# Sorting the edges of a graph network: the second layer of the edge MLP one group late, tile by tile between the counts

## The diff under test

PE: the second layer of group n - 1 is computed in group n, one tile of it behind each of the eight counts (`mix`); the two small matmuls on the flags of spilled edges (`prefixes`) stand behind tile 0, ahead of the second half of the first layer, instead of behind tile 1. DVE: bias and cutoff of group g - 1 (`products`) are applied while the places of group g are made, between the flags and the row numbers of group g, and it is they that now tell POOL to store group g - 1. The one-hot tiles wait for the counts of the group whose buffer they take, and no longer for its second layer. The last group is mixed and multiplied behind the loops.

```diff
@@ tensor @@
                         if j == 0:
+                            if first != 0:
+                                prefixes(n)
                             hidden_layer(1)
-                        if j == 1 and first != 0:
-                            prefixes(n)
-                        if j == H:
-                            pe.wait_ge(silu, 2 * n + 2)
-                        if j >= H:
-                            for t in (2 * (j - H), 2 * (j - H) + 1):
-                                last = nc.tensor.matmul(ps_m[u][0:ST, t * D:(t + 1) * D],
-                                                        hidden[u][:, t * ST:(t + 1) * ST], w2[:], start=True,
-                                                        stop=True, skip_group_check=True)
-                    last.then_inc(mixed, 1)
+                        if first != 0:
+                            mix(n - 1, 1 - u, first, j)
+
+                def mix(m, u, first, t):
+
+                    if t == 0:
+                        pe.wait_ge(silu, 2 * m + 2)
+                        if first is None:
+                            pe.wait_ge(rows_ready, m - 1)
+                    last = nc.tensor.matmul(ps_m[u][0:ST, t * D:(t + 1) * D], hidden[u][:, t * ST:(t + 1) * ST], w2[:],
+                                            start=True, stop=True, skip_group_check=True)
+                    if t == G - 1:
+                        last.then_inc(mixed, 1)
...
                 prefixes(NG)
+                for t in range(G):
+                    mix(NG - 1, (NG - 1) % 2, None, t)
@@ vector @@
-                def group_hots(g, it, u, first):
-                    g_is_0 = isinstance(g, int) and g == 0
+                def group_hots(g, it, u):
                     dve.wait_ge(loaded[u], 64 * it + 64)
-                    if not first:
-                        dve.wait_ge(mixed, g - 1)
-                    dve.tensor_copy(grp[u][:, :, 0:8], tbl[:, bass.ds(g * G, G), :]).then_inc(step, 1)
-                    dve.wait_ge(step, 1 if g_is_0 else STEPS * g - (STEPS - 2))
+                    if not isinstance(g, int) or g >= 2:
+                        dve.wait_ge(counted, g * G - G)
+                    dve.tensor_copy(grp[u][:, :, 0:8], tbl[:, bass.ds(g * G, G), :]).then_inc(grp_made, 1)
+                    dve.wait_ge(grp_made, g + 1)
...
+                def products(m, u):
+
+                    dve.wait_ge(mixed, m + 1)
+                    dve.tensor_tensor(biased[:], ps_m[u][0:ST, :].rearrange("p (g d) -> p g d", g=G),
+                                      b2[:, 2:3, :].to_broadcast([ST, G, D]), ALU.add).then_inc(bias_added, 1)
+                    dve.wait_ge(bias_added, m + 1)
+                    dve.tensor_tensor(rows[u][:, :, 0:D], biased[:], rows[u][:, :, W:W + 1].to_broadcast([ST, G, D]),
+                                      ALU.mult).then_inc(rows_ready, 1)
...
                     nxt(dve.scalar_tensor_tensor(slot_row[:], rank[:], float(NB), grp[u][:, :, 9], ALU.mult, ALU.add))
-                    dve.wait_ge(mixed, g + 1)
+                    if not isinstance(g, int) or g >= 1:
+                        products(g - 1, 1 - u)
                     dve.wait_ge(stored[u], 16 * G * it)
-                    nxt(dve.tensor_tensor(biased[:], ps_m[u][0:ST, :].rearrange("p (g d) -> p g d", g=G),
-                                          b2[:, 2:3, :].to_broadcast([ST, G, D]), ALU.add))
-                    dve.tensor_tensor(rows[u][:, :, 0:D], biased[:], grp[u][:, :, 2:3].to_broadcast([ST, G, D]), ALU.mult)
-                    dve.tensor_copy(rows[u][:, :, D:ROW], grp[u][:, :, 0:6])
+                    nxt(dve.tensor_copy(rows[u][:, :, D:ROW], grp[u][:, :, 0:6]))
                     dve.wait_ge(prefixed, g + 1)
...
-                    dve.tensor_tensor(row_at[u][:], spill_row[:], slot_row[:], ALU.add).then_inc(rows_ready, 1)
-                    assert k[0] == STEPS - 1
+                    dve.tensor_tensor(row_at[u][:], spill_row[:], slot_row[:], ALU.add)
+                    assert k[0] == STEPS
...
-                places(NG - 1, NG // 2 - 1, 1, 0)
+                places(NG - 1, NG // 2 - 1, 1)
+                products(NG - 1, 1)
```

More of the change, by code:

```diff
@@ L292, in sort_edges @@
         const_in, made = sem("const_in"), sem("made")
+        grp_made, bias_added = sem("grp_made"), sem("bias_added")
         loaded = [sem(f"loaded{u}") for u in two]
@@ L455, in _, with link @@
                 dve.tensor_copy(before[:], tri[:])
-                def group_hots(g, it, u, first):
-                    g_is_0 = isinstance(g, int) and g == 0
+                def link(ins, value):
+                    ins.then_inc(step, 1)
+                    dve.wait_ge(step, value)
+                STEPS = 11
+                def group_hots(g, it, u):
                     dve.wait_ge(loaded[u], 64 * it + 64)
-                    if not first:
-                        dve.wait_ge(mixed, g - 1)
-                    dve.tensor_copy(grp[u][:, :, 0:8], tbl[:, bass.ds(g * G, G), :]).then_inc(step, 1)
-                    dve.wait_ge(step, 1 if g_is_0 else STEPS * g - (STEPS - 2))
+                    if not isinstance(g, int) or g >= 2:
+                        dve.wait_ge(counted, g * G - G)
+                    dve.tensor_copy(grp[u][:, :, 0:8], tbl[:, bass.ds(g * G, G), :]).then_inc(grp_made, 1)
+                    dve.wait_ge(grp_made, g + 1)
                     dve.scalar_tensor_tensor(grp[u][:, :, 8], grp[u][:, :, 6], float(NB), grp[u][:, :, 7],
@@ L472, in group_hots, with places @@
                                       ALU.is_equal).then_inc(hots, 1)
[L474 to L483, removed]
+                def products(m, u):
[5 more added lines that the diff above has]
+                                      ALU.mult).then_inc(rows_ready, 1)
+                def places(g, it, u):
+                    at = STEPS * g
                     k = [0]
@@ L517, in places @@
                     nxt(dve.tensor_tensor(spill_row[:], spill_row[:], spills[:], ALU.mult))
-                    dve.tensor_tensor(row_at[u][:], spill_row[:], slot_row[:], ALU.add).then_inc(rows_ready, 1)
-                    assert k[0] == STEPS - 1
-                group_hots(0, 0, 0, True)
-                group_hots(1, 0, 1, True)
-                places(0, 0, 0, 1)
-                with dve.Fori(1, NG // 2) as it:
[L525 to L528, removed]
-                places(NG - 1, NG // 2 - 1, 1, 0)
+                    dve.tensor_tensor(row_at[u][:], spill_row[:], slot_row[:], ALU.add)
+                    assert k[0] == STEPS
+                group_hots(0, 0, 0)
+                group_hots(1, 0, 1)
+                places(0, 0, 0)
+                with dve.Fori(1, NG // 2) as it:
+                    group_hots(2 * it, it, 0)
+                    places(2 * it - 1, it - 1, 1)
+                    group_hots(2 * it + 1, it, 1)
+                    places(2 * it, it, 0)
+                places(NG - 1, NG // 2 - 1, 1)
+                products(NG - 1, 1)
                 at = STEPS * NG
```

## The computation

```python
w_ij = _mlp2(edge_feats, W_rad1, b_rad1, W_rad2, b_rad2)          # silu(x @ W1 + b1) @ W2 + b2
w_ij = w_ij + _mlp2(chi_scalar, W_sph1, b_sph1, W_sph2, b_sph2)
q_i = (node_feats @ Wq).reshape(-1, H, HD)[receivers]
k_j = (node_feats @ Wk).reshape(-1, H, HD)[senders]
alpha = (q_i * w_ij * k_j).sum(axis=-1) / jnp.sqrt(jnp.float32(HD))
alpha = alpha * cutoffs[:, None]
v_j = (node_feats @ Wv)[senders].reshape(-1, H, HD)
out = jax.ops.segment_sum(alpha[..., None] * v_j, receivers, num_segments=node_feats.shape[0]) / AVG_NUM_NEIGHBORS
...
x = _layernorm(x + _L0_gnn_ref(x, edge_attr_8, edge_attr_16, edge_weight, ..., src, dst), axis=-1)
x = _layernorm(x + _L1_gnn_ref(x, edge_index, edge_weight), axis=-1)
x = _layernorm(x + _L2_gnn_ref(x, edge_index, ...), axis=-1)
x = _layernorm(x + _L3_gnn_ref(x, edge_index, ...), axis=-1)
```

## Baseline

| what | value |
|---|---|
| median of three runs | 7663.79 us (7656.80 to 7670.18) |
| the profiled execution: its time, its span | 7655.89 us, 7654.2 us |
| busy share of the span: PE, DVE, ACT, POOL | 88%, 75%, 58%, 32% |
| busy in 1000 to 1118.5 us (ten groups of the sort): PE, DVE, ACT, POOL | 111.0, 85.2, 27.7, 81.1 us |
| granted TensorE clock in that stretch | 1.00 |
| DMA share in that stretch | 0.26 |

### One profiled run, no edit

One profiled execution on the slowest core, in us unless ns is written; L12 is line 12 of the kernel. 1 busy time (PEld: TensorE's weight loads), 2 busy tenths in 40 slices (PEclk: granted clock), 3 DMA queues, 4 the chain that ended last, 5 costly groups with the idle time before them and its releaser, 6 DMA issues. The chain is left out here.

```text
span 7654.2 us, 276919 instructions
## 1 busy us (share of the span) xinstructions
PE 6730.0 (88%) x98547; PEld 5733.0 (75%) x98572; DVE 5770.3 (75%) x16581; ACT 4434.2 (58%) x13728; POOL 2476.3 (32%) x2927
## 2 busy tenths in 40 slices
PE   2699999999999899999994898898995999998888
PEld 1355555555555699999994898898895998998888
DVE  5477777777777699898996799798897766766546
ACT  0122222222222599999994898898994666665545
POOL 0466666666666555454552000000000000000000
PEclk9999999999999999999997999999997999998889
DMA  9522222222222477777775888888894776764645
GB/s 390 186 63 63 63 64 65 63 63 63 63 63 64 131 232 230 227 229 225 231 232 160 294 330 302 303 327 292 319 339 165 205 206 202 203 193 133 185 147 158
DMA packets 629315, 1430.33 MB, mean 187 GB/s; under 512 B 248490, under 2 KB 281073, under 8 KB 625201
## 3 DMA queue, kind: packets, MB, share of 16 engines
q1 hardware_dynamic: 542629, 1234.12, 51.1%
q0 software_dynamic: 71904, 92.78, 4.2%
q10 hardware_dynamic: 14232, 96.26, 3.3%
HBM read 989.29 MB, written 436.68 MB: 186 GB/s over the span
## 5 line engine op out<-in xcount | busy, mean ns | idle before, releaser
L358 POOL DMA_INDIRECT sorted_rows<-sort_rows,sort_row_at x1568 | 1591.3, 1015 | 812.1 <-issue 536.8
L1619 ACT ACTIVATE smooth_msg<-smooth_ps_a,smooth_w_rows 128x64 f32<-128x64 f32 x6000 | 1360.3, 528 | 166.2 <-PE smooth_ps_a L1716 154.2
L389 ACT ACTIVATE sort_count<-sort_ps_c 50x50 bf16<-50x50 f32 x1568 | 324.9, 207 | 1807.0 <-PE sort_ps_c L421 1711.2
L1390 ACT ACTIVATE poly_cast<-poly_mat 128x1536 bf16<-128x1536 uint8 x500 | 714.5, 1475 | 440.8 <-PE poly_ps L1411 366.0
L431 PE MATMUL sort_ps_m<-sort_w,sort_hidden 128*128 128x64 f32 x3136 | 876.8, 434 | 0.0
L410 PE MATMUL sort_ps_h<-sort_attrs,sort_w 24*128 24x512 f32 x784 | 811.8, 1136 | 37.8 <-DMA sort_attrs<-in_attr_t 37.8
L1738 PE MATMUL smooth_ps_s<-smooth_msg,smooth_hot 128*128 128x64 bf16 x7500 | 773.9, 195 | 47.6 <-DVE smooth_last_part L1860 35.2
L417 PEld LDWEIGHTS sort_ps_r<-sort_count,sort_hot_dt 50*128 50x128 bf16 x1568 | 157.7, 101 | 869.6 <-issue 601.3
L1738 PE MATMUL smooth_ps_s<-smooth_rest,smooth_hot 128*128 128x64 bf16 x7500 | 769.3, 194 | 19.6 <-issue 19.6
L1738 PE MATMUL smooth_ps_s<-smooth_last_part,smooth_hot 128*128 128x64 bf16 x7500 | 769.2, 194 | 12.0 <-issue 12.0
L431 PEld LDWEIGHTS sort_ps_m<-sort_w,sort_hidden 128*128 128x128 f32 x3136 | 729.4, 324 | 40.3
(11 more groups left out here) (340 smaller groups left out, 16308.8 us busy)
## 6 DMA issues: line engine op xcount, KB each, us to landing
poly_mat<-counts_t SPq DMA_DIRECT2D x500, 400.0 KB, 3.6
smooth_src<-src_rows SPq DMA_DIRECT2D x150, 960.0 KB, 5.2
smooth_hot<-hot_rows SPq DMA_DIRECT2D x150, 960.0 KB, 7.1
smooth_src<-src_rows SPq DMA_DIRECT2D x150, 640.0 KB, 6.1
smooth_hot<-hot_rows SPq DMA_DIRECT2D x150, 640.0 KB, 7.3
graph_edges<-sorted_rows SPq DMA_DIRECT2D x125, 700.0 KB
hot_rows<-graph_hot SPq DMA_DIRECT2D x125, 640.0 KB, 3.4
src_rows<-graph_hot_t SPq DMA_DIRECT2D x125, 640.0 KB, 3.5
```

What stands on the lines that cost most here:

```text
L358: pool.indirect_dma_start(out=sorted_rows, out_offset=bass.IndirectOffsetOnAxis(row_at[u][:, j:j + 1], 0), in_=rows[u][:, j, :], in_offset ...
L1390: act.activation(cast[u][h][:, DVE_S:HR, :], mat[u][h][:, DVE_S:HR, :], ACT.Copy)\
L1619: last = act.activation(at[:, i, :], ps_a[g % 2][:, i * D:(i + 1) * D], ACT.Copy, scale=w_rows[u][:, c * CHUNK + i:c * CHUNK + i + 1])
```

## Timing with the edit

Run time went up by 0.77%.

The changed kernel takes 7726.61 us (7715.19 to 7732.87), the kernel before 7666.45 us in the same comparison: a ratio of 1.0077, 95% interval 1.0066 to 1.0088. It is 60 us slower, where 96 us less were forecast.

A forecast was written before the change was run, and what follows sets the result against it. PE bounded the sort at 11.85 us per group; afterwards a two-group ring would, at 11.35 us. 0.5 us times 196 is about 98 us less, some 5 us back behind the loops: 7570 us, range 7515 to 7655 us.

The forecast's parts named there:

- 96 us less: Whole kernel: about 98 us less in the sort, some 5 us more for the round behind the loops, 7570 us.
- PE as the limit before: Sort before the change: PE sets the pace at 11.85 us per group; DVE waits about 2.46 us for it.
- PE falls to 11.1 us per group: Sort after the change: PE's own time per group drops from 11.85 us; alone setting the pace, about 7520 us.
- cover PE's waits for ACT's copy of the counts: PE's counts: one 0.53 us tile behind each hides the copy; bare steps had lost about 0.37 us each.
- The ring: Product, stores, landing, DVE's round over two groups: 11.3 + 9.4 us and landing, 22.7 us, 11.35 us per group.
- the landing: Stores landing before the same buffer's six columns are written, two groups on: about 2 us assumed, no row.
- over 3 us the kernel would be slower: Strongest way to slower: a longer landing takes the ring past 11.85 us per group; 4 us gives 7760 us; slower 0.09.

## Looking back

### Why the prediction was wrong

**The cause of the slowdown.** The change moves the moment at which a group's stores are released from the end of its own round to the product in the next one. DVE must see these stores landed two groups on, before it writes the same buffer, and from product to product that makes a ring: 0.88 us to POOL's start, 10.44 us for eight stores, 3.24 us until the last one is seen landed, 9.45 us of DVE's work. With the few groups in which POOL was late it is 24.1 us, or 12.05 us per group, against 11.85 us before, when PE set the pace. Taking this ring apart removes the slowdown. With DVE's wait for the stores put just ahead of the product that writes the buffer, one group later, the kernel took 7652.4 us instead of 7726.6. With the wait and the copy behind it moved past about 1.4 us of DVE work, and nothing else changed, it took 7646.6 us.

**PE as the limit before: right.** DVE waited for PE there, 2.4 us per group. A version of the kernel before in which the second layer's tiles stood alone cost PE 0.75 us more per group, and the kernel took 12.60 us per group instead of 11.85, 7807.2 us in all: all of it went into the time.

**PE falls to 11.1 us per group: wrong, it fell to 11.67.** The prediction let single tiles of the second layer cover PE's waits for ACT's copy of the counts, and took half of the 1.05 us that two of them took side by side for each. A tile alone takes 0.62 us, in the changed kernel and in the version of the kernel before with single tiles. Eight times 0.095 us is 0.76 us, most of the 0.94 us that covering the waits wins (worked out: 11.85 - 0.94 + 0.76 is 11.67). The missed size did not decide the outcome, since the ring was slower than PE; with the second layer in bf16 PE had 3 us less to do and the kernel still took 12.01 us per group, 7699.7 us. But it decides what is left once the ring no longer sets the pace: 0.18 us times 196, 35 us in the sort, less 8 us behind the loop, or 27 us. In three such versions, the two just named and one with the loads split that is told below, the sort ended 23 to 26 us earlier than in the kernel before, and they came out 16 to 19 us faster. So with a short landing the gain would have been some 20 us, not 96.

**The ring: right in kind, and the step that failed is the landing.** The prediction named this ring, its parts and its period of half a round, and put 11.3 us for POOL and 9.4 us for DVE; both hold. For the landing it assumed 2 us, for which it had no row, and said that over 3 us the kernel would be slower. It was 3.24 us, and 11.3 + 9.4 + 3.24 over two groups makes 11.97 us per group; the missing 0.08 us are roundings and groups in which POOL was late. For 3.24 us its own sum would have given about 7690 us.

**What the landing was made of.** SP loads the data of the group after next, 452 KB, as soon as DVE has read the keys for the ranks. In the kernel before this fell on the fourth store of a group:

```profile
908.81 0.36 SPq L318 DMA_DIRECT2D sort_key_row<-key_rows  x1
909.03 0.97 POOL L358 DMA_INDIRECT sorted_rows<-sort_rows,sort_row_at  x1 [0.30 <-issue]
```

The stores that it delayed had four more behind them, and some 8 us until anybody waited. Since the stores now start about 9 us later, the burst falls on the seventh and the eighth, and the eighth is the one whose landing is waited for. The changed kernel by stretches (us, busy time and number of instructions of each engine, granted clock, share of the DMA engines, GB/s):

```profile
907.00:909.00 2.00, 2.00 (x9) 1.58 (x9) 2.00 (x16) 0.41 (x2) 1.70 (x2) 1.00 0.11 36
909.00:911.00 2.00, 2.00 (x4) 0.45 (x4) 1.83 (x8) 0.00 (x0) 1.39 (x3) 1.00 0.17 36
911.00:913.00 2.00, 2.00 (x5) 0.65 (x5) 1.13 (x2) 0.83 (x2) 0.88 (x1) 1.00 0.86 185
```

The DMA share is 0.11 while the fifth and sixth store go out and 0.86 when the last two should. In the trace's packet records, 16 packets of 2240 bytes for a store, the first packets of stores 1 to 8 of this group start 1.55, 1.55, 1.55, 1.58, 1.62, 1.64, 2.99 and 2.24 us after POOL begins to issue them. For the eighth it is 2.64 us on average over the groups of 300 to 2300 us. With block numbers and attributes loaded earlier and only the keys still loaded at that point of the program, the eighth store's first packet started 1.55 us after the start of its issue, the landing fell from 3.24 to 1.30 us and the kernel took 7646.4 us. So a landing without the burst took 1.30 us, less than the 2 us assumed, and the other 1.9 us were a collision that the change itself had made. The Trainium skill (DMA: Bandwidth & Descriptors, Anatomy of one DMA) gives about 2.0 us fixed for a DMA issued by GpSimd, most of it until the write is confirmed; counted from the start of the issue, 0.97 + 1.30 = 2.27 us here, the trace roughly agrees on the sum where the loads are out of the way. It doesn't on the split: of the 2.27 us, 1.72 pass until the store's last packet starts, and 0.55 from there to DVE's copy. The same page (Queues, rings and completion order) says that a DMA engine takes turns between its queues packet by packet. No run here shows the turns themselves, only that in this group the packets of the last two stores start 1.4 and 0.7 us later while the loads run.

**PE's waits for the flags.** They look like a new cost of placing these matmuls earlier: 60.7 us in 300 to 2400 us, up to 1.4 us each. They are a symptom: with the matmuls put back the kernel took 7717.0 us, 12.10 us per group, and in the three versions without the slowdown (7646 to 7652 us) they came to 0.2 us in all at most.

**Left open.** About 9 us of the 60 don't show at the end of the sort. They are no larger than the scatter between the sort's end and the whole time in the other kernels (-10 to +10 us), so whether they have a cause stays open.

### What to carry to other kernels

When work is delayed by a stage in a scheme with two buffers, walk each ring of the new order and divide by the number of buffers: release, transfer, landing, the wait for it, the work up to the next release. A wait for a transfer belongs as late as the work behind it allows, just ahead of the first write that needs the buffer, and that write can often be moved as well; here moving both past about 1.4 us of work was worth 80 us. And look at what else the DMA engines carry at the new moment of the last transfer, since its landing is the one that is waited for. Don't take a matmul's time when it stands alone from a run of equal ones: half of the pair was 0.53 us here, and one alone 0.62 us.

### What the runs showed of the hardware

A 128x64 fp32 tile of the second layer with its 128x128 weights took 0.62 us alone between bf16 matmuls and 1.05 us for two side by side. An estimate from these two figures is 0.19 us for the run and 0.43 us a tile. Eight indirect stores of 128 rows of 280 bytes took POOL 10.4 us, 0.97 us each for most and 0.3 us between them. At 10.9 us per group, with the second layer in bf16 and the wait moved, POOL was next to set the pace. From the end of a store's issue until DVE went on passed 1.30 us without the loads' burst and 3.24 us with it.
